# Loads of the factor's rows: partitions 0 to 31 issued by SyncE instead of ScalarE

### What is the reference?

```python
x0 = xk = e                                   # (B, 39, 16)
for idx, (W, b) in enumerate(params):         # W: (39, fields of xk, 128)
    z = relu(einsum('bhd,bkd,hks->bsd', x0, xk, W) + b[None, :, None])
    if idx != 2:
        xk = z[:, :64, :]; direct.append(z[:, 64:, :])
    else:
        direct.append(z)
logit = concatenate(direct, axis=1).sum(-1)
h = relu(concatenate([logit, dense_ctx], axis=1) @ W_top1 + b_top1)
y = relu(h @ W_top2 + b_top2) @ W_top3
```

### What was edited?

Of the two transfers that ScalarE issued for each part, the one to partitions 0 to 31 is now issued by SyncE, directly after that part's middle partitions; the one to partitions 96 to 127 stays with ScalarE. Transfers, sizes and semaphores are the same.

```diff
-            def load_middle(i, part):
+            def load_lower(i, part):
                 load_rows(sp, i, part, 0, QUARTER, S - QUARTER)
+                load_rows(sp, i, part, 1, 0, QUARTER)
                 if PARTS[part][1] > LAST:
                     load_last(sp, i, part)
...
-            def load_outer(i, part):
-                load_rows(act, i, part, 1, 0, QUARTER)
+            def load_upper(i, part):
                 load_rows(act, i, part, 1, S - QUARTER, S)
```

More of the change, by code:

```diff
@@ L289, in _ @@
             for part in range(len(PARTS)):
-                load_middle(0, part)
+                load_lower(0, part)
             load_shifts(1)
             for part in FIRST_PARTS:
-                load_middle(1, part)
+                load_lower(1, part)
             load_shifts(2)
@@ L312, in _ @@
                         sp.wait_ge(*part_made(AT[2, i], part))
-                        load_middle(i + 2, part)
+                        load_lower(i + 2, part)
                     if q == 0 and c < CHUNKS:
@@ L554, in load_next @@
                 if n == 0 and part in FIRST_PARTS:
-                    load_outer(1, part)
+                    load_upper(1, part)
                 if l == 2 and s + 2 < STEPS:
@@ L558, in load_next @@
                     act.wait_ge(*part_made(n, part))
-                    load_outer(s + 2, part)
+                    load_upper(s + 2, part)
             def dup(l, s):
@@ L582, in _ @@
             for part in range(len(PARTS)):
-                load_outer(0, part)
+                load_upper(0, part)
             act.wait_ge(s_l0, 1)
```

### What does the profiler show before the change?

One profiled execution on the slowest core, in us unless ns is written; L12 is line 12 of the kernel. 1 busy time (PEld: TensorE's weight loads), 2 busy tenths in 40 slices (PEclk: granted clock), 3 DMA queues, 4 the chain that ended last, 5 costly groups with the idle time before them and its releaser, 6 DMA issues.

```text
span 1323.5 us, 11443 instructions
## 1 busy us (share of the span) xinstructions
PE 1195.3 (90%) x3832; PEld 731.3 (55%) x3832; DVE 1102.6 (83%) x745; ACT 544.1 (41%) x575; POOL 849.7 (64%) x504
## 2 busy tenths in 40 slices
PE   0056769999999999999999999999999999999978
PEld 0023336666556666556666665566665666666546
DVE  3036468998999999999999999989999999999972
ACT  0022124444444444444444444444444444444434
POOL 6775457776777788777777777778875544552210
PEclk9988879999999999999999999999999999999989
DMA  5399498999999999999999999999999999896210
GB/s 111 51 218 189 78 198 176 194 185 210 192 199 199 209 202 200 202 205 221 198 194 186 206 202 193 194 209 201 198 203 209 208 200 199 188 197 167 51 43 1
DMA packets 204383, 234.44 MB, mean 177 GB/s; under 512 B 83298, under 2 KB 95443, under 8 KB 204324
## 3 DMA queue, kind: packets, MB, share of 16 engines
q1 hardware_dynamic: 147780, 151.41, 55.5%
q10 hardware_dynamic: 46560, 79.72, 27.4%
q0 software_dynamic: 9984, 2.58, 2.0%
HBM read 229.83 MB, written 3.81 MB: 177 GB/s over the span
## 4 chain that ended last, share of the span: by engine, by line
PE 80%; POOL 7%; DVE 4%; DMA 4%; issue 4%; SPq 0%; ACT 0%; DVEq 0%; POOLq 0%; ACTq 0%
PE z_ps L434 30%; PE z_ps L386 14%; PE z_ps L410 8%; PE z_ps L398 7%; PE z_ps L399 7%; POOL emb L341 6%; PE z_ps L426 4%; PE z_ps L418 4%; PE z_ps L419 4%; DMA x_pair<-x_scratch 2%; DVE s_low L720 2%; DMA x_rep<-x_scratch 1%; DVE prod_ps L695 1%; PE z_ps L409 1%; DVE prod L709 1%
## 5 line engine op out<-in xcount | busy, mean ns | idle before, releaser
L356 POOL TENSOR_TENSOR plow<-prod,p_high 128x1024 fp32r<-128x1024 f32 x128 | 304.7, 2386 | 328.0 <-ACT p_high L545 326.6
L709 DVE TENSOR_TENSOR prod<-x_pair,x_dup 128x2048 f32<-128x2048 f32 x192 | 438.3, 2283 | 30.2 <-DMA x_pair<-x_scratch 28.4
L434 PE MATMUL z_ps<-prod,w 128*128 128x512 f32 x1024 | 463.1, 595 | 0.0
L536 ACT CAST s_high<-prod_ps 128x1536 fp32r<-128x1536 f32 (+1 forms) x192 | 249.5, 1300 | 474.4 <-DVE prod_ps L695 316.8
L341 POOL DMA_INDIRECT emb<-tbl,ids_all x312 | 304.4, 976 | 80.7 <-issue 73.9
L695 DVE TENSOR_TENSOR prod_ps<-x_pair,x_dup 128x1536 f32<-128x1536 f32 (+1 forms) x192 | 304.2, 1584 | 42.6 <-ACT x_dup L565 17.7
L720 DVE TENSOR_TENSOR s_low<-prod_ps,s_high 128x1536 fp32r<-128x1536 f32 (+1 forms) x192 | 268.2, 1397 | 48.4 <-ACT s_high L536 48.2
L434 PEld LDWEIGHTS z_ps<-prod,w 128*128 128x128 f32 x1024 | 195.4, 191 | 195.9 <-issue 185.7
L386 PE MATMUL z_ps<-x_shift,w 117*128 117x512 f32 x434 | 201.8, 606 | 88.5 <-DVE x_shift L744 77.6
L349 POOL TENSOR_TENSOR x_shift<-x_shift,x_rep 117x2048 f32<-117x2048 f32 (+1 forms) x60 | 241.7, 4034 | 12.1 <-DMA x_rep<-x_scratch 11.6
L398 PE MATMUL z_ps<-s_high,w_hi 128*128 128x512 f32 x448 | 215.9, 482 | 20.7 <-ACT s_high L536 14.5
(11 more groups left out here) (67 smaller groups left out, 549.3 us busy)
## 6 DMA issues: line engine op xcount, KB each, us to landing
x_pair<-x_scratch SPq DMA_DIRECT2D x96, 512.0 KB, 11.0
x_pair<-x_scratch ACTq DMA_DIRECT2D x192, 256.0 KB, 9.9
x_shift<-x_scratch SPq DMA_DIRECT2D x62, 546.0 KB
x_pair<-x_scratch SPq DMA_DIRECT2D x64, 384.0 KB, 7.9
x_pair<-x_scratch ACTq DMA_DIRECT2D x128, 192.0 KB, 9.3
x_shift<-x_scratch SPq DMA_DIRECT2D x31, 468.0 KB
x_pair<-x_scratch SPq DMA_DIRECT2D x64, 128.0 KB, 9.9
x_rep<-x_scratch SPq DMA_DIRECT2D x93, 78.0 KB
```

The source lines that it names most:

```text
L356: nc.gpsimd.tensor_tensor(plow[:, at:at + 2, :], prod[:, at:at + 2, :], p_high[:, 2 * j:2 * j + 2, :].bitcast(FP32), ALU.subtract).then_in ...
L434: last = nc.tensor.matmul(z_ps[l][:, :], w_32[:, plain_at(l, t), :], prod[:, U_SLOT[k] + t - a, :], start=False, stop=False)
L536: nc.scalar.copy(s_high[:, g % 2, 0:b - a, :], prod_ps[:, 0:b - a, :]).then_inc(s_hs, 1)
L709: nc.vector.tensor_tensor(prod[:, at:at + b - a, :], x0_pair[:, s % 2, a:b, :], x_in(l, s)[:, :].unsqueeze(1).to_broadcast([S, b - a, N]), ...
```

### What were the times without the change?

| what | value |
|---|---|
| time, median of 3 runs | 1321.18 us (1320.83 to 1323.89) |
| the profiled execution's own time | 1325.34 us |
| span of the profile | 1323.5 us |
| busy: TensorE, VectorE, GpSimd, ScalarE | 1195.3, 1102.6, 849.7, 544.1 us |
| SyncE's queue q1: data, share of 16 DMA engines | 151.41 MB, 55.5% |
| ScalarE's queue q10: data, share | 79.72 MB, 27.4% |
| data moved in the 40th of the span from 165 to 198 us | 198 GB/s |
| shifted rows of one step | 546 KB x2, 468 KB x1, 78 KB x3 |
| VectorE's longest wait for the factor in layer 1 or 2 (110 to 260 us) | 8.5 us |

### Faster or slower?

Run time went up by 0.83%.

The changed kernel takes 1331.32 us (median of five runs, 1325.71 to 1338.66) against 1322.85 us before on the same chips: ratio 1.0083, 95% interval 1.006 to 1.0107. It is slower, by about 11 us by that ratio (the two medians differ by 8.5 us). The profiled execution is the longest of the five, 1338.66 us with a span of 1336.9 us, so the trace shows more lost time than the median has.

The account below looks back on a forecast made before the run. TensorE's matmuls were taken to bound the steady part (change zero), transfers the start. 5 us off 1321.2 there, with two order effects of about 1 us cancelling in the earlier stretch, gave 1316.5 us, range 1309 to 1324.

Parts of the forecast that it names:

- At the start the shifted rows of step 3: Start of the kernel: less competition from ScalarE's queue lets these rows land after about 14 us, taking 5 us off.
- In the steady part nothing but TensorE sets the pace: Middle, 28 or so steps: ScalarE's DMA issues run beside its activations, so moving half to SyncE counts zero.
- Bytes only move between two queues, none are added: DMA queues of SyncE and ScalarE: the change adds no bytes; afterwards ScalarE's queue holds half as much.
- The way to the other side: Steady steps: parts land later behind shifted rows, 0.3 us lost in each of 28 steps, about 1329 us; slower had 0.16.

### Why was the prediction wrong?

The forecast was 1316.5 us (1309 to 1324) and faster; measured were 1331.32 us, ratio 1.0083.

- *At the start the shifted rows of step 3 (the rows that layer 0 needs) land 5 to 6 us earlier, because fewer of ScalarE's bytes compete with them.* Right: they land at 178.81 instead of 183.92 us, after waits of 14.99 and 19.77 us, and by the issue of step 4's shifted rows the changed kernel is 4.4 us ahead (198.22 against 202.64 us). The time between these issues of step 3 and step 4 was 40.80 us before, 36.59 with the change and 34.47 with all rows on SyncE. Two details were off: the 19.77 us run from 164.15 us, when the last of the six transfers is issued, and not from 161.8; and 1321.2 less 5 is 1316.2.
- *In the steady part nothing but TensorE sets the pace, so the middle counts zero.* This is the step that failed. The chain from 600 to 700 us held only matmuls, but that says who was last, not by how little. From step 4 to 31 the changed kernel lost 17.8 us in its trace, in nine steps of up to 39.71 us; undisturbed steps stayed at 35.68 us.
- *Bytes only move between two queues, none are added.* True of the bytes, but what runs beside what has changed. From 9 to 15 us after a step's shifted rows are issued, the DMA engines moved 153 GB/s in the steps in which SyncE also stores a gathered chunk and 161 in the others, instead of 185 and 180. Over 6 us that leaves 0.1 to 0.2 MB undone, by an estimate 0.6 to 1.0 us of work at the rates of before. The missing bytes are ScalarE's: in four such stretches its queue moved 0.56, 0.59, 0.22 and 0.28 MB before, and 0.39, 0.28, 0.04 MB and nothing after, while SyncE's moved at most 0.1 MB more.
- *The way to the other side: parts of the factor land later than VectorE's slack allows, 0.3 us lost in each of 28 steps, 1329 us.* This is near what came, though in fewer and larger pieces. VectorE waited 46.6 us for the factor instead of 16.3 between 260 and 1230 us. The reason given, three quarters of a part in one queue, is not borne out: with all rows on SyncE the kernel took 1332.0 us in a single run, hardly more than with three quarters, and with only the loads running SyncE alone moved the factor's rows in 40.0 and 43.3 us where two queues took 40.2 and 39.2.

The main cause of the slower time: in the steady steps parts of the factor land later than VectorE needs them, and TensorE waits for VectorE. VectorE's waits for the factor rose from 16.3 to 46.6 us, while its waits for ScalarE fell from 28.1 to 12.8 us. The stores do not make it: with the later stores cut to a few rows, and the later loads reading earlier columns, the change still cost 7.0 us (1326.43 against 1319.38), and VectorE waited 46.1 us instead of 7.4. Nor is it confined to the six steps with stores. With the change undone in those six alone the kernel took 1.0036 of before (1.0017 to 1.0054), and with the change in those six alone 1.0017 (0.9993 to 1.0042).

Why the parts land later is shown only in part. The rate in the stretch above goes with it. With the change undone in the six steps with stores, those moved 177 GB/s and the others 167; with the change in those six alone, they moved 151 and the others 179. But the rate does not set the time by itself. With SyncE on partitions 0 to 63 and ScalarE on 64 to 127, each with its bytes of before, the rates were about those of the change in six steps alone, 144 and 180 GB/s, and the kernel took 1347.33 us, ratio 1.021. That run also shows that unequal bytes on the queues are not the cause.

Why the rate falls is not settled either. What that even split and the change share is where ScalarE writes first: on 64 and up or on 96 and up, while the last shifted rows land on 78 to 116. Before, ScalarE began each part on 0 to 31. The Trainium skill, "SBUF — State Buffer", section "Door 1: The DMA port swizzle", says that partitions 0 to 63 are reached through one set of eight ports and 64 to 127 through the other eight. By that rule the change has ScalarE's first rows share ports with those shifted rows. The rates agree only in part: in the steps without stores the even split moved 180 GB/s, as before the change. No run moved only the partitions of the shifted rows, so it stays a conjecture.

The same skill, "DMA: Bandwidth & Descriptors", section "Queues, rings and completion order", says that each DMA engine takes turns between the queues that have work. The earlier landing at the start agrees: with half of ScalarE's bytes gone, the shifted rows' wait fell from 19.77 to 14.99 us.

A second contribution stays open. Cutting SyncE's transfer of 64 partitions into two of 32 in the kernel before, with nothing else changed, cost 0.59% (1329.67 us) at an unchanged rate in that stretch, with 29.9 us of VectorE's waits for the factor. The change also gives SyncE a second transfer per part, and takes one from ScalarE. In the traces the cut lost 2.7 us from step 4 to 31 and the change 17.8 (in executions 0.3 and 7.3 us above their medians), so the second transfer looks like a small part of the steady loss; how much exactly, no run separates.

### What carries over to other kernels?

A chain of matmuls alone says that TensorE is last, not how far the others are behind: with the DMA engines as busy as here, look at the room of the transfers too (bytes moved by each queue in each stretch of a step, beside the busy share) before a change of queues is called free. Moving loads between queues moves them in time against what lands beside them, so check which transfers will then be in flight together and where they write. A change that wins 4.4 us once at the start can lose more in the steady steps behind it: 17.8 us in the same trace.

### What did the runs show that was not expected?

- The DMA engines can be fully busy at very different rates: share 1.06 at 142 and 148 GB/s in the even split's steps with stores, 1.03 at 191 and 195 GB/s in the same steps of before.
- Cutting one transfer per part into two, in the same queue and with the same bytes, cost 0.59%.
- SyncE alone, one queue for 231 MB, took 1332.0 us in its single run, about as long as the change with 191 MB on it (1331.32 us).
